# Cross-attention on three rounded products, and reordered stage boundaries, in a fused decoder kernel

**Profile.** How to read it: one execution, slowest core, us unless ns; L and a number is a source line. 1 busy time by engine, 2 the same in 40 slices (tenths; PEclk the granted TensorE clock), 3 DMA queues, 4 the chain that set the end, 5 groups by cost and what they waited for, 6 DMA issues and landing times.

```text
span 1301.4 us, 16955 instructions
## 1 busy us (share of the span) xinstructions
PE 1160.6 (89%) x5660; PEld 888.7 (68%) x5660; DVE 879.8 (68%) x1420; ACT 578.8 (44%) x1121; POOL 504.4 (39%) x371
## 2 busy tenths in 40 slices
PE   4678743768999999999999999979999999997999
PEld 2333321346788888888888888745788888875887
DVE  6978998976686868686868687563555545544444
ACT  3523423222665756565656565532553534342011
POOL 1374220010564555564646464510554545350000
PEclk9878866869999999999999999979999999998899
DMA  8245425001101010101010102230001010010121
GB/s 309 72 129 190 142 89 194 9 33 41 45 25 53 25 52 24 52 20 57 16 60 16 52 0 63 55 121 25 7 19 31 13 30 0 15 43 32 65 96 65
DMA packets 38834, 77.70 MB, mean 60 GB/s; under 512 B 11395, under 2 KB 19588, under 8 KB 35588
## 3 DMA queue, kind: packets, MB, share of 16 engines
q1 hardware_dynamic: 37188, 71.86, 16.7%
q0 software_dynamic: 1600, 5.24, 1.3%
HBM read 69.75 MB, written 9.44 MB: 61 GB/s over the span
## 4 chain that ended last, share of the span: by engine, by line
PE 74%; DVE 14%; issue 4%; ACT 4%; DMA 2%; POOL 2%; SPq 1%; POOLq 0%; ACTq 0%; DVEq 0%
PE PS L1457 17%; PE PS L1458 17%; PE PS L1459 17%; PE PS L1531 9%; PE PS L1497 6%; DVE blkamax L952 1%; PE PS L1323 1%; PE PS L1628 1%; DVE arena L982 1%; ACT arena L775 1%; DMA cs<-in_freqs 1%; PE PS L1425 1%; PE PS L1597 1%; PE PS L1307 1%; DVE arena L966 1%
## 5 line engine op out<-in xcount | busy, mean ns | idle before, releaser
L563 POOL TENSOR_TENSOR arena<-arena,rsum 128x768 f32<-128x768 f32 x192 | 282.0, 1469 | 440.4 <-DVE rsum L1138 440.4
L1133 DVE TENSOR_REDUCE nmax<-PS 128x1 f32<-128x768 f32 x192 | 183.1, 954 | 149.2 <-PE PS L1459 147.5
L791 ACT ACTIVATE PTH<-PS 128x384 fp32r<-128x384 f32 x256 | 112.0, 490 | 165.8 <-PE PS L1531 165.7
L775 ACT ACTIVATE arena<-PS,nmax 128x768 f32<-128x768 f32 x192 | 173.6, 904 | 25.5 <-DVE nmax L1133 25.3
L1531 PE MATMUL PS<-identf,arena 128*128 128x128 f32 x1152 | 158.0, 273 | 2.3 <-DVE PTL L1181 0.9
L1531 PEld LDWEIGHTS PS<-identf,arena 128*128 128x128 f32 x1152 | 130.1, 140 | 4.9 <-POOL arena L563 3.6
L1181 DVE TENSOR_TENSOR PTL<-PS,PTH 128x384 fp32r<-128x384 f32 x256 | 129.6, 547 | 2.2 <-ACT PTH L791 1.5
L1138 DVE RECIPROCAL rsum<-psum_exp 128x1 f32<-128x1 f32 x192 | 31.5, 164 | 89.3 <-ACT arena L775 84.1
L1497 PE MATMUL PS<-arena 128*96 128x256 f32 x384 | 87.6, 379 | 2.5 <-ACT arena L797 1.0
L797 ACT ACTIVATE arena<-PS 128x384 f32<-128x384 f32 x64 | 31.4, 491 | 127.6 <-PE PS L1531 127.6
L1457 PE MATMUL PS<-WOH,OTH 128*128 128x512 f32 (+1 forms) x192 | 79.0, 412 | 3.8 <-DVE OTL L1154 3.6
(11 more groups left out here) (238 smaller groups left out, 2544.7 us busy)
## 6 DMA issues: line engine op xcount, KB each, us to landing
arena<-in_wq SPq DMA_DIRECT2D x32, 256.0 KB, 2.6
arena<-in_wo SPq DMA_DIRECT2D x8, 1024.0 KB, 4.9
arena<-in_expert_w SPq DMA_DIRECT2D x8, 1024.0 KB, 4.8
arena<-in_wgu SPq DMA_DIRECT2D x11, 512.0 KB, 4.5
arena<-v_dram SPq DMA_DIRECT2D x8, 384.0 KB, 3.4
arena<-in_wq SPq DMA_DIRECT2D x16, 192.0 KB, 2.8
arena<-in_wo SPq DMA_DIRECT2D x4, 768.0 KB, 5.1
arena<-in_wd SPq DMA_DIRECT2D x4, 704.0 KB, 4.6
```

The lines of the kernel that those rows point to most:

```text
L563: pool.tensor_tensor(PR[:, u % 4, :], PR[:, u % 4, :], rsum[:, u % 4:u % 4 + 1].broadcast_to([P, KEYS]), ALU.mult).then_inc(s["pn_ready"], 1)
L775: act.activation(PR[:, slot, :], SC[pair][:, 0:KEYS], ACT.Exp, bias=nmax[:, slot:slot + 1], accum_out=psum_exp[:, slot:slot + 1]).then_inc ...
L791: act.activation(fr(PTH[:, (u // 4) % 2, 3 * half:3 * half + 3, u % 4 * P:(u % 4 + 1) * P]), bank(B_PT[half])[:, 0:3 * P].rearrange("p (k ...
L1133: dve.tensor_reduce(nmax[:, slot:slot + 1], SC[pair][:, 0:KEYS], AX.X, ALU.max, negate=True)\
```

**Timings so far.**

| what | value |
|---|---|
| median of 3 runs | 1300.1 us (1298.41 to 1305.17) |
| profiled execution | 1303.25 us, span 1301.4 us |
| TensorE (PE) busy | 1160.6 us, 89% of the span |
| VectorE (DVE) / ScalarE (ACT) / GpSimd (POOL) busy | 879.8 / 578.8 / 504.4 us |
| chain that ended last, by engine | PE 74%, DVE 14%, issue 4%, ACT 4% |
| 916 to 1131 us (cross-attention groups) | PE busy 214.47 of 215.00 us, granted clock 1.00 |
| 853 to 870 us (into cross-attention) | PE busy 8.58 of 17.00 us, granted clock 0.78 |
| 1192 to 1207 us (into the experts) | PE busy 9.05 of 15.00 us, granted clock 0.67 |

**Computes.**

```python
...
    x = x + _L0_ffn_ref(_layernorm(x, axis=-1), L0_ffn_w_gate, L0_ffn_w_up, L0_ffn_w_down)
    x = x + _L1_attn_ref(_layernorm(x, axis=-1), ...)
    x = x + _L1_xattn_ref(_layernorm(x, axis=-1), ctx_4096, L1_xattn_Wq, L1_xattn_Wk, L1_xattn_Wv, L1_xattn_Wo)
    x = x + _L1_ffn_ref(_layernorm(x, axis=-1), L1_ffn_gate_w, L1_ffn_expert_w)
...
def _L1_xattn_ref(latents, context, Wq, Wk, Wv, Wo):
    hidden = jnp.concatenate([context, latents], axis=1)
    q = (latents @ Wq.T).reshape(b, q_len, H, HD)
    k = (hidden @ Wk.T).reshape(b, s_len, KV, HD)
    v = (hidden @ Wv.T).reshape(b, s_len, KV, HD)
    ...
    scores = jnp.einsum('bkgqd,bksd->bkgqs', q, k) * scale
    attn = jax.nn.softmax(scores.astype(jnp.float32), axis=-1).astype(q.dtype)
    out = jnp.einsum('bkgqs,bksd->bkgqd', attn, v)
    return out.transpose(...).reshape(b, q_len, H * HD) @ Wo.T
```

**Modification.** In cross-attention the key projection, the new values and the head values become three rounded products, so weights, probabilities and values get a high part (ACT) and a low part (DVE or POOL). The new values go through DRAM, and each group's values are loaded from there instead of being copied by POOL. At the end of both attention stages the last head's values are computed and moved out in two halves of the columns. Normalisation from the fourth stage on aggregates statistics and computes the reciprocal root two row tiles at a time. The splits of the next stage's weights, context keys and first experts are placed ahead of the last head's output.

```diff
...
+            def load_values2(group):
+                slices = ev_dram.rearrange("p b (k c) -> p (b k) c", k=KK)
+                for piece, (a, b) in zip(VR2, V2_PIECES):
+                    sp.dma_start(piece, slices[:, a:b, bass.ds(group * HD2, HD2)]).then_inc(s["vr_in"], 16)
...
+                else:
+                    for r in range(RT):
+                        sp.wait_ge(s["vn_ev"], 8 + r + 1)
+                        cols = slice((CTX // P + r % 2) * KV2 * HD2, (CTX // P + r % 2 + 1) * KV2 * HD2)
+                        sp.dma_start(ev_dram[:, r // 2, cols], VNEW2[:, r, :]).then_inc(s[f"vn_out{r % 2}"], 16)
+                    sp.wait_ge(s["vn_out0"], 64)
+                    sp.wait_ge(s["vn_out1"], 64)
+                    load_values2(0)
...
+            sp.wait_ge(s["ot_psum"], NH1 - 1)
+            sp.dma_start(WV2, wv2).then_inc(s["w2_in"], 16)
             sp.wait_ge(s["sc_ready"], UNITS * KV1)
             sp.dma_start(EK[:, :, :, 0:CTX].rearrange("p h b t -> p (h b) t"), ek_dram).then_inc(s["ek_in"], 16)
-            sp.wait_ge(s["ot_psum"], NH1)
-            sp.dma_start(WK2, wk2).then_inc(s["wkv_in"], 16)
-            sp.dma_start(WV2, wv2).then_inc(s["wkv_in"], 16)
-            sp.dma_start(EV[:, :, 0:CTX // P, :].rearrange("p b k c -> p b (k c)"), ev_dram).then_inc(s["ev_in"], 16)
+            sp.wait_ge(s["pt_psum"], 2 * UNITS * KV1)
+            sp.dma_start(WK2, wk2).then_inc(s["w2_in"], 16)
...
             sp.wait_ge(s["sc_ready"], UNITS * (KV1 + KV2))
-            sp.wait_ge(s["vs_ready"], 2 * KV2)
+            sp.wait_ge(s["ot_psum"], GH * (KV1 + KV2) - 1)
             for e in range(2):
                 sp.dma_start(EXW[:, e], expert_w[e]).then_inc(s[f"exw_in{e}"], 16)
...
+                for half in range(2):
+                    rows = slice(2 * half, 2 * half + 2)
+                    pool.wait_ge(s["ln_var"], norm_steps(stage) + half + 1)
+                    pool.tensor_tensor(rstd[:, rows], var_eps[:, rows], minus_half[:, rows], ALU.pow)\
+                        .then_inc(s["ln_rstd"], 1)
...
+                        if first and u == (6 if first_group else 4):
+                            for i, (a, b) in enumerate(V2_PIECES):
+                                pool.wait_ge(s["v_hi"], KV1 + 3 * g + i + 1)
+                                pool.tensor_tensor(fr(VL2[i]), VR2[i], VH2[:, a:b, :], ALU.subtract)\
+                                    .then_inc(s["v_ready"], 1)
...
+            pool.wait_ge(s["w2_hi"], 1)
+            pool.tensor_tensor(fr(WK2L), WK2, WK2H, ALU.subtract).then_inc(s["w2_ready"], 1)
+            for j in range(GH):
+                weight_lo(q_weights(KV1, j), WQL2[:, j], WQ2[:, j], WQH[:, j, :, 0:HD2])
             layer_norm(4)
-            for j in range(GH):
-                weight_lo(q_weights(KV1, j), WQL[:, j, :, 0:HD2], WQ[:, j, :, 0:HD2],
-                          WQH[:, j, :, 0:HD2])
-            pool.wait_ge(s["ev_in"], 16)
+            pool.wait_ge(s["ht_lo"], 2 * KT)
+            pool.wait_ge(s["w2_hi"], 2)
+            pool.tensor_tensor(fr(WV2L), WV2, WV2H, ALU.subtract).then_inc(s["w2_ready"], 1)
...
+                        if not tail and u == 4:
+                            act.wait_ge(s["vn_out0"], 64 if first else 32)
+                            act.wait_ge(s["vn_out1"], 64 if first else 32)
+                        for half in range(2):
+                            act.wait_ge(s["pt_psum"], 2 * U + half + 1)
+                            act.activation(fr(PTH[:, (u // 4) % 2, 3 * half:3 * half + 3, u % 4 * P:(u % 4 + 1) * P]),
+                                           bank(B_PT[half])[:, 0:3 * P].rearrange("p (k c) -> p k c", k=3),
+                                           ACT.Copy).then_inc(s["pt_hi"], 1)
...
+                            for i, (a, b) in enumerate(V2_PIECES):
+                                act.wait_ge(s["vr_in"], 16 * KV1 + 48 * (g - KV1) + 16 * 3)
+                                act.activation(fr(VH2[:, a:b, :]), VR2[i], ACT.Copy).then_inc(s["v_hi"], 1)
                         if u in WQ_SPLIT and not last:
...
                 group(first + groups - 1, True, True)
-                head_out(first + groups - 1, GH - 1)
+                prepare()
+                n = 2 if first else 1
+                for half, (psum, hi, count) in enumerate((("ot_half", "ot_half_hi", n),
+                                                          ("ot_psum", "ot_hi", GH * (first + groups)))):
+                    cols = slice(half * S, (half + 1) * S)
+                    act.wait_ge(s[psum], count)
+                    act.activation(fr(OTH[0:hd, GH - 1, cols]), bank(LAST_OT[half])[0:hd, cols], ACT.Copy)\
+                       .then_inc(s[hi], 1)
...
-                act.wait_ge(wq_in[j], 16 * (KV1 + 1))
-                weight_hi(WQ[:, j, :, 0:HD2], WQH[:, j, :, 0:HD2])
-            act.wait_ge(s["ek_in"], 16)
-            act.wait_ge(s["sc_ready"], UNITS * KV1)
-            for h in range(KV2):
-                act.activation(fr(EKH[:, h, :, 0:CTX]), EK[:, h, :, 0:CTX], ACT.Copy).then_inc(s["kch_ready"], 1)
+            def second_attention_hi():
+                for j in range(GH):
+                    act.wait_ge(wq_in[j], 16 * (KV1 + 1))
+                    weight_hi(WQ2[:, j], WQH[:, j, :, 0:HD2])
+                act.wait_ge(s["ek_in"], 16)
+                act.wait_ge(s["sc_ready"], UNITS * KV1)
+                for h in range(KV2):
+                    act.activation(fr(EKH[:, h, :, 0:CTX]), EK[:, h, :, 0:CTX], ACT.Copy).then_inc(s["kch_ready"], 1)
+                act.wait_ge(s["w2_in"], 32)
+                act.activation(fr(WK2H), WK2, ACT.Copy).then_inc(s["w2_hi"], 1)
+            attention(0, KV1, True, HD1, new_values_out1, second_attention_hi)
+            act.activation(fr(WV2H), WV2, ACT.Copy).then_inc(s["w2_hi"], 1)
...
+                for e in range(2):
+                    act.wait_ge(s[f"exw_in{e}"], 16)
+                    act.activation(fr(EXWH[:, e]), EXW[:, e], ACT.Copy).then_inc(s["exw_hi"], 1)
+            attention(KV1, KV2, False, HD2, new_values_out2, first_experts_hi)
...
                 for r in range(RT):
+                    if stage >= 3 and r % 2 == 0:
+                        dve.wait_ge(s["ln_rstd"], norm_steps(stage) + r // 2 + 1)
                     dve.tensor_scalar(H[:, r, :], X[:, r, :], mean_var[:, r, 0:1], rstd[:, r:r + 1],
                                       ALU.subtract, ALU.mult).then_inc(s["h_ready"], 1)
+            def row_stats(stage, r):
+                dve.bn_stats(stats[:, r, :], X[:, r, :]).then_inc(s["ln_stats"], 1)
+                if r % 2:
+                    dve.wait_ge(s["ln_stats"], RT * (stage - 3) + r + 1)
+                    for i in (r - 1, r):
+                        ins = dve.bn_aggr(mean_var[:, i, :], stats[:, i, :])
+                    step(ins)
+                    dve.tensor_scalar(var_eps[:, r - 1:r + 1], mean_var[:, r - 1:r + 1, 1], 1e-5, None, ALU.add)\
+                       .then_inc(s["ln_var"], 1)
             def transposed(i):
...
-                               .then_inc(s["pt_out0"], 1)
+                        for half in range(2):
+                            ks = slice(3 * half, 3 * half + 3)
+                            dve.wait_ge(s["pt_hi"], 2 * U + half + 1)
+                            dve.tensor_tensor(fr(PTL[:, (u // 4) % 2, ks, cols]),
+                                              bank(B_PT[half])[:, 0:3 * P].rearrange("p (k c) -> p k c", k=3),
+                                              PTH[:, (u // 4) % 2, ks, cols], ALU.subtract)\
...
                 group(first + groups - 1, True, True)
-                head_out(first + groups - 1, GH - 1)
+                prepare()
+                n = 2 if first else 1
+                for half, (hi, ev, count) in enumerate((("ot_half_hi", "ot_half_ev", n),
+                                                        ("ot_hi", "ot_ev", GH * (first + groups)))):
+                    cols = slice(half * S, (half + 1) * S)
+                    dve.wait_ge(s[hi], count)
+                    dve.tensor_tensor(fr(OTL[0:hd, GH - 1, cols]), bank(LAST_OT[half])[0:hd, cols],
+                                      OTH[0:hd, GH - 1, cols], ALU.subtract).then_inc(s[ev], 1)
                 for r in range(RT):
                     output_added(first + groups - 1, r, LAST_BANKS[r])
                     dve.wait_ge(s["y_added"], RT * (first + groups - 1) + r + 1)
-                    dve.bn_stats(stats[:, r, :], X[:, r, :]).then_inc(s["ln_stats"], 1)
+                    row_stats(5 if first else 4, r)
             layer_norm(3)
...
-            attention(0, KV1, True, HD1, lambda: first_rows(KPAIRS + GH - 1))
+            def context_keys_lo():
+                for h in range(KV2):
+                    dve.wait_ge(s["kch_ready"], 4 + h + 1)
+                    dve.tensor_tensor(fr(EKL[:, h, :, 0:CTX]), EK[:, h, :, 0:CTX], EKH[:, h, :, 0:CTX], ALU.subtract)\
```

(153 more changed lines are left out.)

23 lines of the change are left out of this document (8 added, 15 removed).

**Outcome.** Change in run time: -1.5%.

The kernel went from 1300.12 us to 1280.18 us (1277.81 to 1283.38); the ratio is 0.9847, with a 95% interval of 0.9825 to 0.987. The four runs after lie in two pairs, 1277.81 and 1278.02 us, and 1282.34 and 1283.38 us, so the median has some 3 us to either side. The time lies in the predicted range, 6 us above the predicted 1274.

A forecast was written before the change was run, and what follows sets the result against it. TensorE was taken to bound the kernel through the cross-attention groups, with chains through DVE, POOL and ACT at both ends. 14 + 8 + 5 + 1 = 28 us, less 2 us for the first group, gave 1274 us, between 1264 and 1289.

The forecast's parts named there:

- Main cause: Cross-attention groups: each half head's values fall from 2.59 us to about 2.1 us; 32 halves give 16 us, some 14 stay.
- The rival, weight loads pacing short matmuls: Cross-attention head values: 18 matmuls at 0.19 us, 3.4 us per half head, 26 us lost, about 1312 us; slower: chance 0.04.
- The stall through DRAM: First group of cross-attention: the values' way through DRAM may stall ACT, 2 us taken off the sum.
- Into cross-attention: Boundary from the fourth stage, with key projection and new values: together about 8 us gained.
- the last head's eviction hides behind the second half of its product: Way into cross-attention: eviction of 0.61 and 0.70 us hidden, with less waiting before the first add, 1.5 us.
- The overlapped root: Way into cross-attention: the reciprocal root of 1.02 us overlaps the last statistics.
- The normalisation to transposes: Way into cross-attention: POOL no longer splits weights beside the normalisation, which ran at twice its usual length; 1.5 us.
- The key projection to the first row maximum: Cross-attention's key projection, 16.78 us, becomes 48 matmuls of 0.23 us with a cold start, about 14.5 us.
- the 2.5 us for the new values: Cross-attention's new values, 4.10 us for the first, were to give 2.5 us in all.
- Into the experts: Boundary from cross-attention to the experts: split off the path, halved eviction and overlapped root give about 5 us.
- the split of the first expert's weights: Way into the experts: this split, 2.21 us, leaves the path.
- The fourth stage's normalisation: Normalisation ahead of the fourth stage: gives 1 us.

**Why the prediction came out as it did.**

**Main cause: right.** The forecast was that a half head's values fall from 2.59 us (six fp32 matmuls in twelve passes of 256 columns) to about 2.1 us (18 rounded matmuls of 0.12 us), and that 32 of them give some 14 us. The trace after shows 0.118 us for each matmul, groups of 66.84 instead of 70.37 us, and 13.76 us gained from the first transposes of cross-attention to the output projection of its last group. With the head values alone put back the kernel took 1296.14 us against 1280.18, and a group 70.40 us; in the traces that costs 13.7 us, 0.8 of them behind the last group's output projection. Three products in place of fp32 for the head values are the main cause of the 20 us. DVE and ACT absorbed the added splits: TensorE was busy 195.82 of 196.00 us in those groups. That the sum met 14 us is in part luck: it took 0.5 us a half head, 16 us in all, and struck off 2 us because the last group was to wait for ACT and POOL. A half head gave 0.44 us, which makes 14.1, and the last group gained 3.40 us (60.77 to 57.37), nearly as much as the middle ones.

**The rival, weight loads pacing short matmuls, did not come.** It put a half head at 3.4 us and the kernel at 1312 us (1314 with the 2 us set aside for the first group). The weight loads of the head values take 0.16 us each in the trace, those of the scores 0.19 us, yet matmuls of 256 columns followed each other every 0.118 us.

**The stall through DRAM, 2 us, did not show.** The first group of cross-attention is 3.30 us shorter (60.21 to 56.91 us). Six half heads lie in it, 2.6 us at 0.44 us each, and the rest can be put down to the new values. TensorE waited 0.5 us for another engine there, for POOL, as in the kernel before.

**Into cross-attention: the step that failed.** The forecast was that the last head's eviction hides behind the second half of its product, 1.5 us, as part of 8 us for that boundary (its terms add up to 8.8). It overlooked that the splits of the next stage's context keys had been put in front of that eviction, in the order in which ACT and DVE work, and that their load does not land early enough for them. The load was issued at 838.59 us instead of 835.99, because the queue first waits for the next to last head and sends the value weights; it took 12.7 us, with 1.5 MB of weights beside it, instead of 9.5. It landed at 851.27 us, as the first half of the product was ending. Only then came the keys' high parts on ACT (3.91 us), the key weights' high part (1.47 us), and 4.63 us of low parts on DVE beside them. The last head's output was evicted by ACT from 856.48 us and by DVE from 857.02 us, and the first residual add came 3.04 us later than before, relative to the stage, instead of 1.5 us earlier. With the splits moved behind the eviction the first add came 1.52 us earlier than before, just the forecast term, and the kernel took 1277.11 us. So the splits ahead of the last eviction, which their load let start too late, are what cost the boundary its gain. An earlier load of the keys alone might not have cured it: the key weights, whose split stood there too, were issued at 840.72 us and took 12.2 us, to about 852.9. No run tried it.

**The other terms at that boundary** came near. The overlapped root gave 0.76 us for about 1. The normalisation to transposes gave 1.63 us for 1.5, because POOL split weights beside it in the kernel before (4 rows in 4.63 us) and no longer does (2.13 us). The key projection to the first row maximum gave 2.81 us for 2.3, less 0.88 us because its start now waits for the low parts of the rows. In the traces of the kernels with the head values or the first experts' split put back, which leave this boundary as it is, that stretch is 1.1 us shorter still (26.07 and 26.11 us against 27.22), and the boundary gives 3.1 to 3.4 us rather than 1.92: the profiled execution of the changed kernel is the low end. Of the 2.5 us for the new values, 0.64 us came ahead of the first transposes; behind them, up to the last group's output projection, the kernel with only the head values put back is 0.89 us shorter than the kernel before.

**Into the experts: one term mis-sized.** The forecast was 5 us, of which 2.21 us for the split of the first expert's weights. 3.88 us came. Up to the first residual add it was 2.54 us, of which 0.94 us were lost again with the head values put back, as two half heads lie there; the rest is the halved eviction; the overlapped root gave 0.86 us, and 0.10 us came behind it. From the first copy of the transposed rows to the first expert product, where the split had stood, it was 0.38 us. Beside the split the gate logits had run on TensorE, 32 small matmuls of 4.7 us at a granted clock of 0.76, ending 0.14 us before the first expert product. With the split put back alone, the stretch grew by 0.38 us. A step on the chain is worth only its lead over the next one to end.

**The fourth stage's normalisation** gave 1.95 us where 1 was forecast, all of it behind the last residual add ahead of it (8.51 to 6.53 us). In the profiled execution 1.43 us were lost behind it, up to the next to last head of that stage. The three experiments lose only 0.3 to 0.4 us there, so about 1.1 us of it go to one block at a lower clock, and not to the change (told at the end).

The key projection, the new values, the halved evictions and the overlapped root were not undone one by one: their sizes are differences between traces, and their causes are argued, not shown.

**What to carry to other kernels.**

Where TensorE sets the pace and fp32 matmuls are issued as several passes, three rounded products can be the cheaper form, if the other engines have room for the splits; the gain per group can be read off the chain before anything is built. Work placed early "because the engine is idle" is in order with what follows it: check that its input lands early enough for the work to be done before the eviction that stands behind it, or it becomes a wait on the path. Here splits that could start at 851.3 us held back until 856.5 us an eviction that was due at about their start. Before a step is counted as gained, look for what runs beside it: its worth is the distance to the second to end.

**What the runs showed of the hardware that had not been expected.**

**TensorE's clock after a short pause differs between executions of the same instructions.** At a block of eight matmuls for the new values of the fourth stage, which no experiment touched, the chain of the changed kernel has:

```profile
319.52 5.40 PE PS L1695 x8
```

and that of the kernel with the keys' split moved:

```profile
318.77 3.70 PE PS L1696 x8
```

All three experiments and the kernel before show 3.70 us. The windows ahead of the block and in it, changed kernel:

```profile
312.52:319.52 7.00, 3.70 (x8) 1.44 (x8) 5.89 (x10) 3.16 (x6) 2.89 (x2) 1.00 0.10 39
319.00:322.00 3.00, 2.48 (x5) 1.25 (x6) 0.47 (x1) 0.00 (x0) 0.00 (x0) 0.82 0.12 44
322.00:326.00 4.00, 4.00 (x12) 2.07 (x12) 0.00 (x0) 0.60 (x1) 0.00 (x0) 0.71 0.00 0
```

With the keys' split moved:

```profile
311.77:318.77 7.00, 3.70 (x8) 1.44 (x9) 5.88 (x10) 3.16 (x6) 2.89 (x2) 1.00 0.10 38
319.00:326.00 7.00, 7.00 (x25) 3.93 (x25) 2.05 (x4) 2.70 (x6) 0.07 (x1) 1.00 0.10 39
```

In the 7 us ahead of the block TensorE had been busy 3.70 us in both, with the same pause of 2.37 us right before it, and the granted clock fell towards its lower level, 1.2 GHz, only in the first. Why it fell there stays open; 1.7 us in one profile are no ground for a reading of the change.

**POOL can hold a DVE operation for the whole of its own.** In the kernel with the keys' split moved, POOL's timeline has:

```profile
853.21 3.46 POOL L641 TENSOR_TENSOR WK2L<-arena,WK2H 128x1536 fp32r<-128x1536 f32 x1 [9.97 <-ACT WK2H L913]
...
867.67 4.39 POOL L645 TENSOR_TENSOR WV2L<-arena,WV2H 128x1536 fp32r<-128x1536 f32 x1 [6.79 <-DVE HTL L1014]
```

DVE's operation of 0.17 us, started at 855.17, ended at 856.70, when POOL's first split ended; an add and a row statistic beside that same split kept their 0.67 and 0.69 us. The keys' low parts took 7.91 us beside the second split, and 4.63 us without: one of the four took 4.50 us instead of 1.21. The Trainium skill, SBUF — State Buffer, section "Who interferes with whom", says that DVE and GpSimd share one pair of ports, held for a whole instruction. The trace agrees, with 1.53 us for 0.17.
